# One Taylor batch more behind the trees, GpSimd's queue in another order, and an output written in token order with the last tree's results added to it

### What does this kernel compute?

```python
# x: 8 batches of 512 tokens of 128 features (4096 tokens)
xn = layernorm(x)
attn = taylor_linear_attention(rms_norm(xn, gamma))   # 8 heads of 16; q and k expanded to [1, x, x*x/sqrt 2]
                                                      # then @ w_out
# fast feedforward: each token walks a binary tree of depth 8 and uses one of 256 leaves
def fff(x, nw, nb, w1, b1, w2, b2, act):
    node = 0
    for _ in range(8):
        node = 2 * node + 1 + (x @ nw[node] + nb[node] > 0)
    leaf = node - 255
    return act(x @ w1[leaf] + b1[leaf]) @ w2[leaf] + b2[leaf]
xm = (xn - mean(xn)) / sqrt(std(xn) + 1e-5)
q, k, v = fff(xm, q...), fff(xm, k...), fff(xm, v...)  # relu
y = xm + softmax(q @ k.T / sqrt(128)) @ v
out = x + attn + y + fff(y, f...)                      # gelu
```

### Which lines change?

- `EARLY` goes from 7 to 6: Taylor batches 6 and 7 both run after the softmax attention. GpSimd still makes the products of batch 6; VectorE makes those of batch 7. The destinations for tree f are worked out between the steps of batch 6.
- GpSimd scatters for trees q and k in turns, two batches at a time. Of tree v's 32 scatters 24 come between the 8 pieces of tree k's weights, each of which also waits until tree q has stored more results. The first 24 gathers of q come between the pieces of tree v's weights.
- A row of `slots_f` holds y and the token's number alone (129 numbers in place of 257), and its scatter waits for no Taylor batch.
- The sum x + attention + y is written to `out` in token order by 8 plain DMAs of SyncE. The last tree's results are copied from PSUM by VectorE and added to `out` in memory by the 63 indirect DMAs (`compute_op=ALU.add`), after those 8 have landed.
- The loads of tree f's rows go each to a place of its own, as one DMA for each trio in place of two.

```diff
 W_PIECES = 8
+ROWS_AHEAD = 5
 PARTS = 3
...
-EARLY = BATCH - 1
+EARLY = BATCH - 2
 SPANS = 2
...
-    slots_f = nc.dram_tensor("slots_f", (SLOTS, 2 * D + 1), FP32, kind="Internal").ap()
+    slots_f = nc.dram_tensor("slots_f", (SLOTS, D + 1), FP32, kind="Internal").ap()
     bias_parts = nc.dram_tensor("bias_parts", (PARTS, TREES * BIAS_LEN), BF16, kind="Internal").ap()
...
     token_rows = sb("token_rows", [P, TILES, 2 * D + 1])
-    xn_all = token_rows[:, :, 0:D]
-    x_all = token_rows[:, :, D:2 * D]
+    x_all = token_rows[:, :, 0:D]
+    xn_all = token_rows[:, :, D:2 * D]
     token_id = token_rows[:, :, 2 * D:2 * D + 1].bitcast(I32)
-    unused_row = sb("unused_row", [P, 2 * D + 1])
+    unused_row = sb("unused_row", [P, D + 1])
     eye = sb("eye", [P, P])
...
     ranks = weights(0)[0][:, 0:TILES * QKV * GROUPS].rearrange("p (t g) -> p t g", t=TILES)
-    xT = [weights(0)[1][:, n * SEQ:(n + 1) * SEQ] for n in range(EARLY)] + [xT_late[:, :]]
+    xT = [weights(0)[1][:, n * SEQ:(n + 1) * SEQ] for n in range(EARLY)] + [xT_late[:, n, :] for n in range(BATCH - EARLY)]
     assert cut_at[0] <= W_COLS + TILES * D
...
-    base_rows = arena[1][:, 0:SLOT_TILES * (D + 1)].rearrange("p (t d) -> p t d", d=D + 1)
+    def rows_f(n):
+        a, at = (region, n) if n < ROWS_AHEAD else (arena[1], n - ROWS_AHEAD)
+        return a[:, at * TRIO * (D + 1):(at + 1) * TRIO * (D + 1)].rearrange("p (t d) -> p t d", d=D + 1)
+
     negmax = sb("negmax", [P, TPB])
...
-                src, base = (slots[r], None) if r < QKV else (slots_f[:, 0:D], slots_f[:, D:2 * D + 1])
-                src = src.rearrange("(n t p) d -> n p t d", p=P, t=TRIO)
+                src = slots[r].rearrange("(n t p) d -> n p t d", p=P, t=TRIO)
                 sp.wait_ge(scattered[r], 16 * TILES)
...
                                  src[bass.ds(n, 1), :, :, :].rearrange("a p t d -> p (a t) d")).then_inc(two["rows_in"][b], 16)
-                    if r == QKV:
-                        sp.wait_ge(two["base_in"][b], (it + k // 2) * 16)
-                        src_b = base.rearrange("(n t p) d -> n p t d", p=P, t=TRIO)
-                        sp.dma_start(base_rows[:, bass.ds(n * TRIO, TRIO), :], src_b[n] if isinstance(n, int) else
-                                     src_b[bass.ds(n, 1), :, :, :].rearrange("a p t d -> p (a t) d")).then_inc(
-                                         two["base_in"][b], 16)
...
                 load(0, TRIOS - 1)
+
+            def load_rows_f(n):
+                b, turn = turn_of(QKV, 0, n)
+                sp.wait_ge(two["rows_in"][b], turn * 16)
+                sp.dma_start(rows_f(n), slots_f.rearrange("(n t p) d -> n p t d", p=P, t=TRIO)[n]).then_inc(
+                    two["rows_in"][b], 16)
+
+            def start_output(n):
+                sp.dma_start(out.rearrange("(t p) d -> p t d", p=P)[:, n * TPB:(n + 1) * TPB, :],
+                             x_all[:, n * TPB:(n + 1) * TPB, :]).then_inc(s["out_begun"], 16)
...
+
+            for n in range(EARLY):
+                sp.wait_ge(s["a_z"], n + 1)
+                start_output(n)
...
             load_biases(sp, QKV)
-            load_rows(QKV)
+            for n in range(EARLY, BATCH - 1):
+                sp.wait_ge(s["t_added"], n + 1)
+                start_output(n)
+            sp.wait_ge(scattered[QKV], 16 * TILES)
+            for n in range(ROWS_AHEAD):
+                load_rows_f(n)
+            sp.wait_ge(s["t_added"], BATCH)
+            start_output(BATCH - 1)
+            for n in range(ROWS_AHEAD, TRIOS):
+                load_rows_f(n)
...
             step(nc.gpsimd.memset(unused_row[:, :], 0.0))
-            nc.gpsimd.iota(unused_row[:, 2 * D:2 * D + 1].bitcast(I32), pattern=[[0, 1]], base=TOKENS,
+            nc.gpsimd.iota(unused_row[:, D:D + 1].bitcast(I32), pattern=[[0, 1]], base=TOKENS,
                            channel_multiplier=0).then_inc(s["unused_ready"], 1)
...
             pool.wait_ge(s["zeroed"], 16 * QKV)
-            for r in range(QKV):
-                for t in range(TILES):
-                    if r == 0 and t % TPB == 0:
-                        pool.wait_ge(s["dest_ready"], t // TPB + 1)
-                    pool.indirect_dma_start(slots[r], bass.IndirectOffsetOnAxis(ap=dest[:, t, r:r + 1], axis=0),
-                                            xn_all[:, t, :], None).then_inc(scattered[r], 16)
+
+            def scatter(r, t):
+                pool.indirect_dma_start(slots[r], bass.IndirectOffsetOnAxis(ap=dest[:, t, r:r + 1], axis=0), xn_all[:, t, :],
+                                        None).then_inc(scattered[r], 16)
+
+            for n in range(0, BATCH, 2):
+                for r in range(2):
+                    for t in range(n * TPB, (n + 2) * TPB):
+                        if r == 0 and t % TPB == 0:
+                            pool.wait_ge(s["dest_ready"], t // TPB + 1)
+                        scatter(r, t)
...
-            def load_weights(r):
-
+            def load_piece(r, n):
                 w1_v, w2_v, _, _ = weights(r)
-                load_biases(pool, r)
-                with pool.Fori(0, W_PIECES) as it:
-                    for to, src in ((w1_v, w1[r]), (w2_v, w2[r])):
-                        cols = src.shape[1] // W_PIECES
-                        pool.dma_start(to[:, bass.ds(it * cols, cols)], src[:, bass.ds(it * cols, cols)]).then_inc(w_in[r], 16)
-
+                for to, src in ((w1_v, w1[r]), (w2_v, w2[r])):
+                    cols = src.shape[1] // W_PIECES
+                    pool.dma_start(to[:, n * cols:(n + 1) * cols], src[:, n * cols:(n + 1) * cols]).then_inc(w_in[r], 16)
+
+            BESIDE = 3
+            for t in range(TILES - BESIDE * W_PIECES):
+                scatter(2, t)
             pool.wait_ge(s["t_added"], EARLY)
-            load_weights(1)
+            load_biases(pool, 1)
+            for n in range(W_PIECES):
+                if n:
+                    pool.wait_ge(two["stored"][0], 16 * n)
+                load_piece(1, n)
+                for t in range(TILES - BESIDE * (W_PIECES - n), TILES - BESIDE * (W_PIECES - n - 1)):
+                    scatter(2, t)
...
                 pool.wait_ge(two["stored"][c], 16 * used(1, c))
-            load_weights(2)
-            for t in range(TILES):
+            load_biases(pool, 2)
+            for n in range(W_PIECES):
+                load_piece(2, n)
+                for t in range(BESIDE * n, BESIDE * (n + 1)):
+                    gather(q_all[:, t, :], t, 0, dest, s["q_in"])
+            for t in range(BESIDE * W_PIECES, TILES):
                 gather(q_all[:, t, :], t, 0, dest, s["q_in"])
...
                     pool.wait_ge(s["dest_ready_f"], t // TPB + 1)
-                if t == EARLY * TPB:
-                    pool.wait_ge(s["t_added"], BATCH)
                 pool.indirect_dma_start(slots_f, bass.IndirectOffsetOnAxis(ap=dest_f[:, t, :], axis=0),
-                                        token_rows[:, t, :], None).then_inc(scattered[QKV], 16)
-
+                                        token_rows[:, t, D:2 * D + 1], None).then_inc(scattered[QKV], 16)
+
+            pool.wait_ge(s["out_begun"], 16 * BATCH)
             for n in range(TRIOS):
...
                     pool.indirect_dma_start(
-                        out, bass.IndirectOffsetOnAxis(ap=base_rows[:, n * TRIO + t, D:D + 1].bitcast(I32), axis=0),
-                        res[b][:, t, :], None, bounds_check=TOKENS - 1, oob_is_err=False).then_inc(two["out_done"][b], 16)
+                        out, bass.IndirectOffsetOnAxis(ap=rows_f(n)[:, t, D:D + 1].bitcast(I32), axis=0), res[b][:, t, :], None,
+                        bounds_check=TOKENS - 1, oob_is_err=False, compute_op=ALU.add).then_inc(two["out_done"][b], 16)
             for n in range(2):
...
                     over_weights(i - 1)
+                if i is EARLY:
+                    for b in range(2):
+                        slots_of(step, 1, onehot_f, dest_f, "_f", 1, b)
                 if not last:
                     key_products(dve, V, i + 1)
+                if i is EARLY:
+                    for b in range(2):
+                        slots_of(step, 1, onehot_f, dest_f, "_f", 2, b)
+                    for b in range(2):
+                        slots_of(step, 1, onehot_f, dest_f, "_f", 3, b)
                 add_constant(i, 0)
...
-            def add_base(r, it, k):
+            def result_back(r, it, k):
...
                     dve.wait_ge(two["res_ready"][b], turn + 1)
-                    dve.wait_ge(two["base_in"][b], (it + k // 2) * 16 + 16)
                     dve.wait_ge(two["out_done"][b], (it + k // 2) * 16 * TRIO)
-                    V.tensor_tensor(res[b], bank(6 + b, TRIO * D).rearrange("p (t d) -> p t d", d=D),
-                                    base_rows[:, bass.ds((it * 2 + k) * TRIO, TRIO), 0:D], ALU.add).then_inc(two["summed"][b], 1)
```

(59 more changed lines are left out.)

### What did one profiled run look like?

One profiled execution on the slowest core, in us unless ns is written; L12 is line 12 of the kernel. 1 busy time (PEld: TensorE's weight loads), 2 busy tenths in 40 slices (PEclk: granted clock), 3 DMA queues, 4 the chain that ended last, 5 costly groups with the idle time before them and its releaser, 6 DMA issues.

```text
span 668.6 us, 14895 instructions
## 1 busy us (share of the span) xinstructions
PE 537.2 (80%) x4430; PEld 444.9 (67%) x4430; DVE 403.8 (60%) x1254; ACT 272.1 (41%) x684; POOL 358.6 (54%) x435
## 2 busy tenths in 40 slices
PE   0667999999879996978999997999995822877760
PEld 0335667777658995968899995878874512766650
DVE  6979399999725663645666672566678310665640
ACT  1253466556423442433455545565670300322210
POOL 7160014456777785277714004777557772476772
PEclk9997999999997998988999997999997765999975
DMA  8992124447614669597656542122107435544400
GB/s 267 404 358 76 37 58 108 114 115 231 223 53 144 187 190 337 164 291 240 187 159 175 143 148 91 54 84 84 41 1 268 131 106 140 133 138 123 131 10 0
DMA packets 98904, 99.34 MB, mean 149 GB/s; under 512 B 10101, under 2 KB 83346, under 8 KB 98048
## 3 DMA queue, kind: packets, MB, share of 16 engines
q1 hardware_dynamic: 51696, 46.96, 22.7%
q0 software_dynamic: 13648, 30.32, 14.4%
q10 hardware_dynamic: 33504, 21.27, 12.1%
HBM read 49.85 MB, written 48.58 MB: 147 GB/s over the span
## 4 chain that ended last, share of the span: by engine, by line
PE 64%; DMA 9%; DVE 8%; issue 7%; POOL 5%; ACT 3%; DVEq 0%; SPq 0%; ACTq 0%; POOLq 0%
PE psum L1415 10%; PE psum L1448 9%; DMA rows<-slots 7%; PE psum L1304 5%; PE psum L1500 4%; PE psum L1397 4%; PE psum L1520 4%; POOL slots_f L523 4%; PE psum L1313 3%; PE psum L1430 3%; PE psum L1414 2%; PE psum L1447 2%; DVE arena L323 2%; PE psum L1287 2%; PE psum L1507 2%
## 5 line engine op out<-in xcount | busy, mean ns | idle before, releaser
L463 POOL DMA_INDIRECT slots<-token_rows,dest x96 | 96.5, 1005 | 100.5 <-DVE dest L725 72.5
L1415 PE MATMUL psum<-arena,leaf_place 128*128 x504 | 118.3, 320 | 0.0
L1448 PE MATMUL psum<-arena,leaf_place 128*128 x504 | 115.3, 313 | 0.1
L1397 PE MATMUL psum<-eye,rows 128*128 128x128 f32 x252 | 70.8, 288 | 36.0 <-DMA rows<-slots_f 21.3
L467 POOL DMA_INDIRECT sort_then_gather<-sorted_out,dest x64 | 61.2, 956 | 70.4 <-DMA sorted_out<-leaf_place 47.1
L1415 PEld LDWEIGHTS psum<-arena,leaf_place 128*128 128x128 f32 x504 | 81.0, 202 | 3.7
L530 POOL DMA_INDIRECT out<-leaf_place,arena x63 | 61.6, 979 | 39.0 <-DVE leaf_place L826 21.6
L1448 PEld LDWEIGHTS psum<-arena,leaf_place 128*128 128x128 f32 x504 | 79.7, 199 | 4.1 <-issue 0.2
L323 DVE TENSOR_TENSOR arena<-arena 128x480 f32<-128x480 f32 (+14 forms) x210 | 72.4, 422 | 4.7 <-ACT arena L995 4.6
L1447 PE MATMUL psum<-arena,leafT 72*128 x252 | 57.0, 226 | 20.7 <-issue 17.2
L1069 ACT ACTIVATE leaf_place<-psum 128x384 f32<-128x384 f32 x84 | 41.2, 490 | 78.0 <-PE psum L1430 77.6
(11 more groups left out here) (219 smaller groups left out, 1178.2 us busy)
## 6 DMA issues: line engine op xcount, KB each, us to landing
slots<-arena SPq DMA_DIRECT2D x3, 4032.0 KB, 24.9
rows<-slots SPq DMA_DIRECT2D x63, 192.0 KB
sorted_out<-leaf_place ACTq DMA_DIRECT2D x63, 192.0 KB
slots_f<-unused_row ACTq DMA_DIRECT2D x6, 1349.2 KB
arena<-in_w SPq DMA_DIRECT2D x2, 2176.0 KB, 10.4
arena<-in_w POOLq DMA_DIRECT2D x16, 272.0 KB, 7.0
arena<-in_w SPq DMA_DIRECT2D x2, 2048.0 KB, 12.3
arena<-in_w POOLq DMA_DIRECT2D x16, 256.0 KB, 7.3
```

What stands on the lines that cost most here:

```text
L463: pool.indirect_dma_start(slots[r], bass.IndirectOffsetOnAxis(ap=dest[:, t, r:r + 1], axis=0), xn_all[:, t, :], None).then_inc(scattered[r ...
L1397: last = T.transpose(bank(b)[:, t * P:(t + 1) * P], rows[b][:, t, :], eye[:, :])
L1415: last = T.matmul(to, rowsT[b][:, t * P:(t + 1) * P], w1_v[:, bass.ds(g * COLS, COLS)], start=False, stop=True)
L1448: last = T.matmul(to, hidT[b][:, t * P:(t + 1) * P], w2_v[:, bass.ds(g * D, D)], start=False, stop=True)
```

### How long did it take before?

| What | Value |
|---|---|
| time, median of 3 runs | 671.32 us (669.72 to 672.97) |
| time of the profiled execution, and its span | 670.27 us, 668.6 us |
| PE / DVE / ACT / POOL busy | 537.2 / 403.8 / 272.1 / 358.6 us |
| share of the chain that ended last: PE, DMA, DVE, issue, POOL | 64%, 9%, 8%, 7%, 5% |
| PE busy and granted clock, 200 to 245 us (tree q) | 44.55 of 45 us, 0.91 |
| the same, 245 to 265 us (weights of tree k are copied) | 14.15 of 20 us, 0.94 |
| the same, 285 to 300 us (weights of tree v are copied) | 10.56 of 15 us, 0.89 |
| the same, 410 to 501 us (softmax attention) | 89.64 of 91 us, 0.98 |
| the same, 501 to 564 us (scatter for tree f, Taylor batch 7) | 29.66 of 63 us, 0.67 |
| the same, 564 to 650 us (tree f) | 66.51 of 86 us, 0.94 |

### Faster or slower?

New time over old: 1.0072, so slower.

The changed kernel takes 674.45 us (median of 16 runs, 669.93 to 680.53) against 669.62 us (16 runs, 665.53 to 672.97) for the kernel before, run beside it: ratio 1.0072, 95% interval 1.004 to 1.0104. It is slower by 0.7%: little, but the interval does not reach 1. Forecast had been 645.5 us, and 633 to 660 us as the range.

What follows compares the result with a forecast made beforehand. The prediction took TensorE to set the pace up to the first tree and GpSimd's output scatters to set the last tree's. Sum: 671.3 - 18.8 - 6 + 1 - 3 + 1 = 645.5 us, range 633 to 660 us.

Steps and rivals of the forecast that it cites:

- the prediction's term for the last tree: Last tree, at GpSimd's rate: 63 output scatters become additions, costing the same to issue, landing within about 3 us; 1 us allowed.
- The counter-case: Output scatters: adding takes 0.45 us more each, 63 times; with two further failures, ends near 675 to 680 us; slower 0.05.
- two other steps: Tree passes and late Taylor batches: no gain in the former, and the late chain 10 us behind the rows.
- One batch fewer ahead of the trees starts them 18.8 us earlier: Before the first tree, where TensorE sets the pace: taking out one Taylor batch starts the trees 18.8 us earlier.
- About 6 us back in the tree passes: Three tree passes: TensorE waits 13.9 us for rows; spreading the weight copy between scatters or gathers returns some 6 us.
- The second late Taylor batch costs about 1 us: Before the last tree: a second batch of about 19 us fits TensorE's 20.18 us idle time; 1 us lost.
- A TensorE that does not idle keeps its clock and shortens the first trio by 3 us: Start of the last tree: without idling TensorE keeps its clock, making the first trio perhaps 3 us shorter.

### Why was the prediction wrong?

**The main cause: an indirect DMA that adds in memory took GpSimd 1.55 us to issue where one that writes took 0.98.** With the 0.30 us between two of them, an output scatter went from 1.28 to 1.86 us, and there are 63. The last tree was at GpSimd's rate already before the change (all gaps between outputs but one, of 1.71 us, were near 0.30), so the difference counts in full: 81.0 us from the first to the last output became 115.2. With the addition alone taken out of the changed kernel it took 642.36 us in place of 674.45; with the addition alone put into the kernel before, that took 697.79 us (one run) in place of 668.67. The step that failed is the prediction's term for the last tree: it allowed 1 us, on the condition that an adding scatter costs the same to issue, and the intervals took 34.2 us more. No row of before showed such a scatter, and the whole forecast hung on that condition.

**The counter-case had the mechanism, but its sum was wrong and its chance too small.** The prediction named as the strongest way to the other side that each adding scatter takes 0.45 us more, 63 times, and put the end near 675 to 680 us only if two other steps failed as well. The surcharge was 0.57 us. But 63 x 0.45 = 28.4 us in place of the 1 us allowed makes 672.9 us of its 645.5 with nothing else going wrong, 1.6 us below the time measured; with the other two failures (6 and 9 us) it makes 688. So the one term without a measurement behind it was by itself enough to undo the whole gain, and the case got a 5% chance.

**Was it the landing, VectorE or TensorE?** No. VectorE did wait 58.1 us for output DMAs in the changed kernel (44.2 and 13.9 us for its two groups), which looks like a result buffer that is freed late, and TensorE's granted clock was 0.73 from 545 to 662 us, against 0.92 in that stage before. But GpSimd's gap between two outputs stayed at 0.30 us throughout, so it never stood longer for either; with plain scatters and the same copy and buffers the interval was 1.29 us. The Trainium skill, page "DMA: Bandwidth & Descriptors", section "SWDGE vs HWDGE vs iDMA", says that for DMAs issued from GpSimd its own cores compute the descriptors, and that a DMA which accumulates can be issued from GpSimd alone. The traces agree as far as they show it: the adding scatters came with 112 more packets each in the software queue (20192 against 13136 in all) and with 0.57 us more of GpSimd's time. That the packets are the reason for the time was not tried.

**One batch fewer ahead of the trees starts them 18.8 us earlier: right in kind, somewhat less.** Tree q's first rows came 15.9 us earlier in the profiled run of the changed kernel (184.06 against 199.99), and 15.4 to 18.4 us earlier in the three other kernels with the batch moved. In all four the end of the last early batch, from its last group of sixteen matmuls to the first rows, took 9.9 us where it had taken 9.1. TensorE was longer at the lower level of its clock there: the batch's final eight matmuls took 2.08 us in place of 1.71. The rest differs from run to run.

**About 6 us back in the tree passes: right.** From tree q's first rows to the softmax attention the kernel took 205.9 us before and 194.3 after, 11.5 us less; but the kernels with plain scatters and with the old output, which have the same queue order, took 199.0 us each, 6.9 us less, and a second trace with the old order (the kernel before with adding outputs) took 203.8. The reason given, waits for rows, is part of it: these fell from 13.9 us to 7.6, 10.9 and 10.5. The remainder in the changed kernel is that the same 1576 matmuls kept TensorE busy for 183.5 us in place of 189.3, at a granted clock of 0.98 in place of 0.95. The prediction also took this gain and the earlier start as independent, and they are not: with GpSimd's old order put back the changed kernel took 697.18 us, because tree k's weights came behind 96 scatters and TensorE stood 21.2 us for them. The earlier start was worth 2.7 us at the attention without the new order and 23.6 to 27.5 us with it.

**The second late Taylor batch costs about 1 us: right in the changed kernel.** From the start of the attention to tree f's first rows it was 156.6 us before (562.44 - 405.84) and 157.5 after (535.87 - 378.37); with plain scatters it was 159.9, 3.3 us more. The 20.2 us in which TensorE had waited for the scatters took in the whole batch. Both chains ended nearly together: the last scatter was issued at 529.13 and the first loads of rows at 531.66, and TensorE got its release from the last addition to x at 535.87, 0.8 us after its previous work.

**A TensorE that does not idle keeps its clock and shortens the first trio by 3 us: it did not keep it.** From the first rows to the first output it was 13.5 us before and 11.7 after. Of these 1.7 us 0.9 lie ahead of the first leaf matmul, where TensorE had waited 1.17 us for a second load of rows. The clock gave the other 0.8. TensorE came to the first rows at the lower of its two levels even without the long idle time: its last eight matmuls ahead of them, at 533.01 us, took 2.08 us, where eight of the same line took 1.16 at 173.03, and in the 8 us up to the first rows it had stood for 0.9, 1.4, 0.7 and 0.8 us. Pairs of leaf matmuls took 0.55 us until 540.6 us, and 0.28 from 541.5 on.

**A term that the prediction did not have:** the time from the end of the last issue to the end of the span fell from 10.7 us (668.6 - 657.9) to 6.4 (670.8 - 664.4). It softened the loss: -28.3 us up to the first output, +34.2 in the intervals, +0.6 in the last scatter itself, -4.3 in the tail gives the +2.2 us between the two spans.

**How good was the rest of the sum?** With plain scatters in the changed kernel the time is 642.36 us, beside the 645.5 forecast. In that kernel's profiled run the terms are -18.4 us for the start (forecast -18.8), -6.9 in the tree passes (-6), +3.3 for the late batch (+1), -1.1 for the first trio (-3) and -1.1 in the output intervals (+1): -24.1 together, as between the spans (644.5 - 668.6), where -25.8 was forecast. The small errors cancel in part, which is luck; the one large error is the price of the addition.

### What carries over to other kernels?

An operation that no row of the profile shows has no duration, and "if it costs the same" can then be the largest term of the sum. Multiply its count by half of its nearest relative's duration (a rule of thumb; here the surcharge was 0.57 us on 0.98) and see whether the verdict survives. Ask first which engine issues it and whether that engine already sets the pace of the stage; here an addition that VectorE did in 0.56 us for three scatters, and whose place a copy of 0.56 us took, was moved into the DMAs at 0.57 us for every scatter on GpSimd, which had no time to spare. A change of several parts is also worth taking apart: the late batch and the new queue order without the new output took 655.43 us against 668.67, 2.3% faster (interval of the ratio 0.9695 to 0.9841). When a stage is moved forward, check that the queue which feeds the next stage moves as well, and when a consumer seems to wait for a landing, look at the producer's gaps before blaming the landing.

### What did the runs show of the hardware?

- An indirect DMA of 128 rows of 512 bytes with `compute_op=ALU.add` took GpSimd 1.55 us (the first one 1.61), without it 0.98 us (the first 1.00), plus 0.30 us between two in both cases, and this held for 63 in a row in each kernel that had them. It brought 112 more packets in the software DMA queue each time.
- After the last output scatter the span went on for 10.7 us in the three kernels with plain scatters (before: 668.6 - 657.89; changed kernel without the addition: 644.5 - 633.79; new order with old output: 658.7 - 647.99) and for 6.4 to 6.5 us in those with adding ones (670.8 - 664.38 in the changed kernel, 696.2 - 689.71 with the addition put into the kernel before, 695.3 - 688.90 with the old queue order). What is done in that time, and why it is 4.3 us shorter, is open; no run was made for it.
- The Trainium skill, page "DMA: Bandwidth & Descriptors", section "Rules for kernel authors", says to wait for an earlier DMA's semaphore before an accumulating DMA touches the same bytes. The changed kernel waits in that way for its 8 plain output DMAs ahead of the first addition, and it cost nothing here: GpSimd's last wait before its first output, 17.51 us long, was ended by VectorE's first result.
